# Delta layer: the next chunk's layer norm and constant products in the wait for the solve, U's products chunk by chunk, and a 256-column constant product ahead of each group of block products

## The edit

Four things. In chunk 0 the transposition of x, its mean, its variance and their evictions move from between the block products to before the first of them; the centring becomes a product with the centring matrix, whose result ScalarE squares and copies. Nine 512-column constant products stand in and behind this in chunk 0, ten in the same place in chunk 1. A 256-column constant product stands ahead of each of the 12 groups of block products, behind the group's first wait. U0's products run block by block with the heads inside, not head by head.

```diff
-NORM_AFTER = ((JOINED, TO_64, 0), (PART, TO_128, 0), (JOINED, TO_128, 0))
+NORM_AFTER = (PART, TO_128, 0)
+SOLVE_FILL = (10, 6)
+FILLED = tuple(join for join in JOIN_ORDER if join[0] != WHOLE_W)
...
+            x_banks = turn_banks[0:2] if attend else (p[6], p[7])
...
                     def turn_x():
                         pe.wait_ge(x_loaded, 16)
-                        if attend:
-                            pe.wait_ge(pm_ready, H1)
                         for b in range(NB):
-                            ins = pe.transpose(p[6][:, b * P:(b + 1) * P], xin[:, b, :], ident)
+                            ins = pe.transpose(x_banks[0][:, b * P:(b + 1) * P], xin[:, b, :], ident)
                         ins.then_inc(x_turned, 1)
 
                     def mean_x():
                         pe.wait_ge(xt_ready, 1)
-                        pe.matmul(p[7], mean_m, xt[:, (t + 1) % 2, :], start=True, stop=True).then_inc(mean_ready, 1)
+                        pe.matmul(x_banks[1], msk[:, M_CENTRE, :] if attend else mean_m, xt[:, (t + 1) % 2, :],
+                                  start=True, stop=True).then_inc(mean_ready, 1)
...
                     pe.wait_ge(kt_ready, H1)
+                    if ahead:
+                        turn_x()
+                        occupy(turn_banks[1])
+                        mean_x()
+                        for _ in range(2):
+                            occupy(turn_banks[0])
+                        variance(NEXT_LN, x_banks[0], every)
+                        pe.wait_ge(xc_ready, 1)
+                    for _ in range(SOLVE_FILL[ahead]):
+                        occupy(turn_banks[1])
+                    if ahead:
+                        pe.wait_ge(rstd_ready, 1)
                     pe.wait_ge(pm_ready, 1)
                     pe.wait_ge(p1_zeroed, 1)
                     pe.wait_ge(th_zeroed, 1)
                     for kind, i, g in JOIN_ORDER:
                         if (kind, i, g) == (PART, TO_32, 1):
                             pe.wait_ge(pm_ready, 4)
+                        if (kind, i, g) in FILLED:
+                            first = groups[g][0]
+                            pe.wait_ge(*((t0_ready, joined, t_ready)[i], first + 1) if kind == PART else
+                                       (p1_taken, count(first, i)))
+                            occupy(join_banks[first][:, 0:SECOND], SECOND)
                         for h in groups[g]:
                             (first_products, second_products, whole_w)[kind](h, i)
-                        if ahead and (kind, i, g) in NORM_AFTER:
-                            (turn_x, mean_x, lambda: variance(NEXT_LN, p[6], every))[NORM_AFTER.index((kind, i, g))]()
                         if behind and (kind, i, g) in OUTPUT_AFTER:
                             (sums_o, output, mean_1, variance_1)[OUTPUT_AFTER.index((kind, i, g))](0)
                     pe.wait_ge(vb_ready, 1)
                     pe.wait_ge(rstd_ready, 1)
-                    for h in range(H1):
-                        for b in range(NB):
+                    for b in range(NB):
+                        for h in range(H1):
                             ins = pe.matmul(p[6 + h // 4][rows_of(h), b * P:(b + 1) * P],
                                             vb[:, b, h * DV:(h + 1) * DV], tt[:, h, b, :],
                                             start=True, stop=True, skip_group_check=True)
...
+                    def take_centred():
+
+                        a.wait_ge(mean_ready, 1)
+                        a.activation(lsq[:], x_banks[1], ACT.Square).then_inc(lnsq_ready, 1)
+                        a.activation(xc[:], x_banks[1], ACT.Copy).then_inc(xc_ready, 1)
...
+                    if ahead:
+                        take_x()
+                        take_centred()
+                        rstd(1, x_banks[0], every)
                     for heads in groups:
...
-                        if ahead and (kind, i, g) == NORM_AFTER[1]:
-                            v.wait_ge(xt_ready, 1)
-                            centre(NEXT_LN, xt[:, (t + 1) % 2, :], p[7], every)
+                        if ahead and (kind, i, g) == NORM_AFTER:
+                            link(v.tensor_copy(xn_edge[:, 0:KS - 1], xn_edge[:, C:C + KS - 1]))
+                            normed(NEXT_LN, xn[:], every)
```

More of the change, by code:

```diff
@@ L558, in _ @@
                             mean_x()
-                            variance(NEXT_LN, p[6], every)
+                            variance(NEXT_LN, x_banks[0], every)
                         if behind:
@@ L866, in take_x @@
                         a.wait_ge(x_turned, 1)
-                        a.activation(xt[:, (t + 1) % 2, :], p[6], ACT.Copy).then_inc(xt_ready, 1)
+                        a.activation(xt[:, (t + 1) % 2, :], x_banks[0], ACT.Copy).then_inc(xt_ready, 1)
+                    def take_centred():
+                        a.wait_ge(mean_ready, 1)
+                        a.activation(lsq[:], x_banks[1], ACT.Square).then_inc(lnsq_ready, 1)
+                        a.activation(xc[:], x_banks[1], ACT.Copy).then_inc(xc_ready, 1)
                     def take_u(b):
@@ L1053, in _ @@
                             spread_diagonal(h)
-                        if ahead and heads[0] == 0:
-                            take_x()
                         if behind and heads[0] == 0:
                             inverse_o(0)
-                    cols = every if ahead else part_of(0)
-                    square(1, cols)
-                    rstd(1, p[6] if ahead else p[7], cols)
+                    if behind:
+                        square(1, part_of(0))
+                        rstd(1, p[7], part_of(0))
                     a.wait_ge(kd_ready, H1)
@@ L1475, in _ @@
                             centre_1(0)
-                    if ahead:
-                        link(v.tensor_copy(xn_edge[:, 0:KS - 1], xn_edge[:, C:C + KS - 1]))
-                        normed(NEXT_LN, xn[:], every)
                     if behind:
```

## The program it belongs to

```python
xn = (x - mean(x)) / sqrt(var(x) + 1e-5)                   # layer norm ahead of each layer
q, k, v = silu(causal_conv(xn @ Wq|Wk|Wv))                 # 6 heads, DK = 128, DV = 32
beta, g = sigmoid(xn @ Wb), -exp(A_log) * softplus(xn @ Wa + dt_bias)
for each token t:                                          # one state per head, 128 x 32
    S = S * exp(g_t)
    u_t = (v_t - k_t S) * beta_t
    S = S + k_t u_t^T
    o_t = q_t S
o = o * rsqrt(mean(o^2) + eps) * norm_w * silu(xn @ Wg);  out = o @ Wo
```

## Baseline

| | us |
|---|---|
| time, median of 3 runs | 863.85 (863.12 to 865.27) |
| the profiled execution: span of its slowest core, core 6 | 865.2 |
| spans of the 8 cores | 852.7 to 865.2 |
| TensorE, VectorE, ScalarE, GpSimd busy | 782.0, 651.7, 562.5, 473.7 |
| chunk 0: last transposition of keys starts; first block product starts | 81.78; 89.00 |
| chunk 0: heads 3 to 5's first block product starts | 95.48 |
| chunk 0: U0's products end | 130.37 |
| chunk 1: last transposition of keys starts; first block product starts | 222.25; 227.38 |
| chunk 1: U0's products end | 270.09 |

### Its profile

The page is one execution under the profiler, slowest core; times in us unless marked ns, Lnnn a source line. Parts: engine busy times, 40 slices in busy tenths (PEclk is TensorE's granted clock), DMA queues, the critical chain, the costliest instruction groups (busy, mean ns, idle before and its releaser), DMA issues. The chain is left out here.

```text
span 865.2 us, 23755 instructions; the slowest of 8 cores (852.7 to 865.2 us)
## 1 busy us (share of the span) xinstructions
PE 782.0 (90%) x8877; PEld 565.9 (65%) x8877; DVE 651.7 (75%) x1371; ACT 562.5 (65%) x1167; POOL 473.7 (55%) x545
## 2 busy tenths in 40 slices
PE   4695699988689879999999999999999999999985
PEld 2374585455577535777777777777777777777774
DVE  2838634847862468988889888888889888899963
ACT  2655434448332346777887788877788778877874
POOL 2640604361423168767776776667676676666720
PEclk9878577679759999999999999999999999999999
DMA  3002100001202151254224422352226222222220
GB/s 99 1 7 49 22 2 1 1 1 37 39 3 95 69 173 45 70 150 97 65 60 134 120 62 66 76 178 54 66 68 181 68 55 65 61 66 58 63 65 16
DMA packets 57185, 56.37 MB, mean 65 GB/s; under 512 B 22896, under 2 KB 55408, under 8 KB 56304
## 3 DMA queue, kind: packets, MB, share of 16 engines
q1 hardware_dynamic: 57072, 54.86, 24.3%
HBM read 21.10 MB, written 1.90 MB: 27 GB/s over the span
## 5 line engine op out<-in xcount | busy, mean ns | idle before, releaser
L1941 POOL TENSOR_TENSOR turn<-turn,rs 128x512 f32<-128x512 f32 x120 | 122.7, 1043 | 101.2 <-ACT rs L1838 101.2
L1932 POOL TENSOR_TENSOR turn<-prod 128x512 f32<-128x512 f32 x120 | 153.3, 1278 | 0.0
L2001 DVE TENSOR_TENSOR prod<-banks,tt_tabs 128x1024 f32<-128x1024 f32 x120 | 145.5, 1214 | 4.3 <-PE banks L1652 3.4
L1652 PE MATMUL banks<-w2s,y 128*128 128x512 f32 x240 | 122.9, 593 | 0.0
L1961 POOL TENSOR_TENSOR sqh<-sq 128x256 f32<-128x256 f32 x120 | 87.2, 728 | 60.0 <-ACT sq L1814 59.0
L1814 ACT ACTIVATE sq<-banks 128x512 f32<-128x512 f32 x120 | 70.6, 588 | 11.2 <-DVE prod L2001 6.5
L1670 PE MATMUL banks<-msk,turn 128*128 128x128 f32 x480 | 74.0, 277 | 3.4 <-DVE at_kx L2031 1.6
L1710 PEld LDWEIGHTS banks<-pre_v,pt 128*32 128x32 f32 x1920 | 49.7, 108 | 27.4 <-ACT ot L1869 21.2
L1710 PE MATMUL banks<-pre_v,pt 128*32 128x130 f32 x1920 | 66.1, 277 | 0.0
L1689 PE MATMUL banks<-at_kx,qt 128*32 128x128 f32 x1920 | 64.9, 276 | 0.0
L1670 PEld LDWEIGHTS banks<-msk,turn 128*128 128x128 f32 x480 | 54.5, 141 | 13.9 <-issue 10.6
(11 more groups left out here) (242 smaller groups left out, 1801.5 us busy)
## 6 DMA issues: line engine op xcount, KB each, us to landing
pre_v<-v_tok SPq DMA_DIRECT2D x360, 65.0 KB, 2.1
w2s<-in_weights SPq DMA_DIRECT2D x4, 2713.5 KB, 13.4
pre_v<-v_tok SPq DMA_DIRECT2D x236, 32.5 KB, 1.9
act_room<-in_weights SPq DMA_DIRECT2D x1, 2713.5 KB, 13.0
act_room<-in_weights SPq DMA_DIRECT2D x1, 2048.0 KB, 9.3
w1s<-in_w SPq DMA_DIRECT2D x1, 966.0 KB, 7.7
lower<-pre_v SPq DMA_DIRECT2D x12, 64.0 KB, 1.8
sub_a<-lower SPq DMA_DIRECT2D x4, 192.0 KB, 2.8
```

Source lines behind the costliest of these rows:

```text
L1652: pe.matmul(a_bank(n), shifted(y, t), w[t // MT % WSLOTS][:, at:at + 512], start=True, stop=True).then_inc(proj_done, 1)
L1932: gp.tensor_tensor(turn[:, r % ROTS, :, :].rearrange(halves, s=2), prod[:, r % 2, 0, :, :].rearrange(halves, s=2), prod[:, r % 2, 1, :, :] ...
L1941: gp.tensor_tensor(turn[:, r % ROTS, :, :], turn[:, r % ROTS, :, :], along(rs[:, s % 2, kind, :], DH), ALU.mult).then_inc(rot_done, 1)
L2001: v.tensor_tensor(prod[:, r % 2, :, :, :], a_bank(n).rearrange("p (h d) -> p h d", h=HU).unsqueeze(1) .to_broadcast([P, 2, HU, DH]), tabs[ ...
```

## Timing with the edit

The kernel now needs 1.8% more time.

The changed kernel takes 882.81 us (877.50 to 883.08, 4 runs) against 864.56 us (863.12 to 867.19, 4 runs) for the kernel before: a ratio of 1.0179 with a 95% interval of 1.0153 to 1.0205. It is 18 us slower; 855 us had been forecast, with 848 to 867 as the range.

What follows compares the result with a forecast made beforehand. TensorE's half-clock stream was taken to bound the joining of both chunks. Gains of 6.2 us in chunk 0, about 1.2 in chunk 1 and perhaps 2 more made about 9 us: 855 us forecast, range 848 to 867.

Steps and rivals of the forecast that it cites:

- In the joining TensorE's stream sets the end, at half clock: Joining of both chunks: TensorE's own stream was claimed to set the end, at clock 0.50 and busy throughout late on.
- The clock will stay at 1.00 with the constants: Joining of both chunks: the added constants were to hold TensorE's clock at 1.00; the whole forecast gain hung on it.
- The precedent: An earlier stage with TensorE busy 6.38 of 10 us, mostly with such constants, that kept its clock.
- A constant costs 0.45 us at full clock and 0.9 us at half: Twelve half-width constants per chunk: about 0.45 us each at full clock, 5.4 us a chunk, some 3 us on the path.
- The late start: Constants before the first block product delay the joining 4 to 5 us; with heads 3 to 5's load, some 2.5 remain.
- The norm's products leave the stream: Chunk 0: mean and variance, some 4 us, with the transposition's 1 us, leave TensorE's busy stream.
- At full clock a chunk's joining gains 7 us, less 2 us for waits: Joining, per chunk: about 15 us of half-clock products would run in 8 us; 2 us off for VectorE and ScalarE waits.
- U0's products save 1.7 us a chunk: U0's 24 products, 3.39 us, change column group each time and should take about 1.7 us, estimated from a fourfold overlap.
- The strongest way to slower: Joining: clock falls to half despite the constants, each costing about 0.9 us, plus the late start: about 872 us; slower 0.16.

## Afterwards

### Why the prediction was wrong

The main cause of the 18 us: the 256-column constants ahead of the groups of block products do not keep TensorE's clock, and so stand at half clock in TensorE's stream, which sets the end of each chunk. The stage in question is the joining, the small block products that build the inverses and the W products behind them; a constant is a product whose result nobody reads, one ahead of each of the 12 groups per chunk. In the changed kernel the clock falls to 0.50 (1.2 GHz) at 95 to 99 us in chunk 0 and at 235 to 239 us in chunk 1, on every core, for 27 to 34 us each time, and each constant then adds 1.15 us. With these constants alone taken out the kernel took 866.5 us, level with the kernel before (ratio 0.9998, 0.9977 to 1.0019), 16.3 us less than the changed kernel. The second cause is the 512-column constants ahead of the first block product, which start the joining 5 to 6 us late in each chunk: with these alone taken out it took 872.1 us, 10.7 us less.

Point by point:

- *In the joining TensorE's stream sets the end, at half clock.* Right. Where a group's constant is taken out the next product moves up by its whole 1.15 us, and where the clock is full the joining shortens with it.
- *The clock will stay at 1.00 with the constants, since a stage with TensorE busy for 6.38 of 10 us, mostly with constants, kept it.* This is the step that failed. None of the 16 joinings in the changed kernel (8 cores, 2 chunks) kept it; it fell 3 to 6 us after their start. With two constants per group 3 of 16 did, with three all 16. The precedent was read by TensorE's busy time, and that did not tell: with two constants per group TensorE was busy for all 3.00 us of a window at 0.50 in one core and at 1.00 in another of the same execution. Nor does idle time alone explain the fall. Ahead of it TensorE was busy for 2.31 and then 1.74 of 3.00 us, but the precedent (kernel before, core 6) has such a stretch too, and kept its clock:

```profile
308.00:311.00 3.00, 1.82 (x4) 0.59 (x4) 2.35 (x3) 1.55 (x3) 1.49 (x2) 1.00 0.92 304
```

What sets the two apart is the work: the joining's products fill a 32x32 or 64x64 part of the array, those of the precedent all of it. In the kernel before and in the changed one, 0.50 lasted through TensorE's busiest time on small products and ended 3 to 6 us after the start of the W products, the first whole-array products in a row, in all 32 joinings. That the share of small products is the cause fits all of this but was not tested by itself: more constants add whole-array work and also fill the idle time at the beginning. The Trainium skill's page "TensorE: Matmul & The Clock Gate", section "What's actually happening", says that "the default state is throttled, and activity releases the throttle". The return of the clock in the W products agrees with that; the 3.00 of 3.00 us at 0.50 ahead of them show that TensorE's busy time in the profile is not to be taken for this activity.

- *A constant costs 0.45 us at full clock and 0.9 us at half; 3 of 5.4 us a chunk fall on the path.* Too small, by about a factor of three. From start to start it is 0.63 and 1.15 us. At half clock about 0.4 us come with each constant whatever its columns: with 64 columns in place of 256 it still moved the next product by 0.62 us, and the kernel took 874.0 us. And nearly all of it is on the path: from heads 3 to 5's first block product to U0's the two chunks take 32.6 and 35.8 us with them and 24.8 and 29.1 us without, and from the last transposition of keys to U0's 10.4 and 8.1 us more with them than without.
- *The late start is 4 to 5 us a chunk, of which half is hidden, since heads 3 to 5 wait for their load.* Wrong. The start is 5.3 and 5.9 us later, and nothing of it is hidden there. Without the 256-column constants heads 3 to 5's first block product follows the first one of all by 6.0 us in chunk 0 with the late start, and by 6.1 us when the 512-column constants are out too and the joining starts 4.3 us earlier; in chunk 1 it is even 7.7 us against 6.5 us. In the kernel before, their load landed at 95.0 us and VectorE took the blocks up at once. In the changed kernel it was issued at 91.70 us and landed 2.9 us later, but VectorE turned (transposed) the blocks, the second line here, only at 99.62 us, behind its last evictions for heads 0 to 2:

```profile
98.95 0.75 DVE L1482 TENSOR_TENSOR pre_v<-banks,t 128x128 f32<-128x128 f32 x3
99.62 0.69 DVE L1454 STREAM_TRANSPOSE at_kx<-at_kx 128x128 f32<-128x128 f32 x3
```

What gives some of the late start back is the clock: with the 256-column constants out, it falls later and for a shorter time, and the 512-column ones cost 4.8 us in all.

- *The norm's products leave the stream: about 5 us in chunk 0.* Nearly: with all added constants out, the stretch from heads 3 to 5's first block product to U0's is 26.8 us and not 31.0 us, 4.2 us less.
- *At full clock a chunk's joining gains 7 us, less 2 us for waits.* It never ran so in the changed kernel, but the sum had it too small. With three constants per group and the clock at 1.00, that stretch takes 28.7 us in chunk 0. Taking off 1.49 us for the constants of each of its eight groups leaves 16.8 us, against 26.8 us with no added constants and mostly half clock: by this estimate the clock is worth 10 us there. The one core that kept its clock in chunk 0 with two constants per group gives the same: 25.3 us, less eight times 1.06 us, is 16.8 us. The 4.80 us that the prediction took for twelve W products at half clock had their end at full clock; in the changed kernel, with the clock at 0.50 until their last 0.2 us, they took 5.43 us.
- *U0's products save 1.7 us a chunk.* Nearly: running them block by block took 1.94 us and not 3.39 us, a gain of 1.45 us. The Trainium skill's page "TensorE: Matmul & The Clock Gate", section "Part 3: Packing small matmuls — row/col tiling", says that products on different tiles of the array overlap. The trace agrees, with 1.75 times the speed for the same 24 products when neighbours lie on different columns.
- *The strongest way to slower: the clock falls, about 872 us.* The mechanism is the one that happened, given a chance of 0.16 and 10.8 us too little: a constant was priced at 0.9 us in it where it measured 1.15 us, and half of the late start was still counted as hidden. It should have had the larger chance, because the rows of before had TensorE busy throughout on small products at 0.50.

So the clock is worth more than was thought, but constants enough to keep it cost more still. With three per group at 1.00 throughout the kernel took 873.6 us in a single run; with none of them, and otherwise the same, 866.5 us. The kernel without any added constant, which keeps only the moved norm and U0's order, took 861.7 us, a gain of 0.5% over the kernel before (ratio 0.9950, 0.9933 to 0.9967).

What stays open: the median core lost 15 us (875.8 us against 860.6 us) and the timed median 18 us. In the longer executions one or two cores end late, and no trace of such an execution was at hand. Nor is it shown why, with two constants per group, some cores kept the clock and others did not.

### What to carry to other kernels

TensorE's busy time did not tell here whether constants would keep its clock, so take the precedent from a stretch with products of the same shapes. Price the case where they do not keep it: then each costs its half-clock time and a fixed part in the stream. One run with two or three times as many tells whether the number of constants is the trouble, and one with none whether the clock is worth it at all. A later start is hidden only if the stage's next hand-off does not itself hang on an engine's order that begins with the delayed work.

### What the runs showed of the hardware

Once the clock was at 0.50 in the joining, it stayed there for 17 to 41 us, also while TensorE was busy for 3.00 of 3.00 us, mostly on products in 32x32 and 64x64 parts of the array. One whole-array product of 256 columns per group did not change that, nor did the norm's two of 512 columns in the kernel before. With one, two and three such products per group 0, 3 and 16 of 16 joinings ran at full clock, each from one profiled execution, and with two it differed between cores that run the same program. A 64-column constant product of float32 moves its successor by 0.62 us at half clock and a 256-column one by 1.15 us.
